# Another order of the 668 work items that two interleaved batches give to five engines

## The chip, the cores and the metric

The kernel runs on the 8 cores of one Trainium2 chip. Each core gets 2 of the 16 batch entries (called batch 0 and batch 1 below) and computes them alone; the cores exchange nothing. The time is the device time in microseconds (us) of the slowest core. The kernel before takes 490.72 us, the median of 3 runs (489.77 to 490.75).

The engines are TensorE (PE, with its weight loads PEld), VectorE (DVE), ScalarE (ACT), GpSimd (POOL) and SyncE (SP), which issues the transfers. Each has its own queue and works it off in order.

## The reference

Two layers, each with an attention and a feed-forward part whose outputs are added to the input. Cut to what matters:

```
x = L0_attn_x                                   # 16 x 512 x 128, float32
xn = layernorm(x)
x = x + L0_attn(xn) + L0_ffn(xn)
xn = layernorm(x)
x = x + L1_attn(xn) + L1_ffn(xn)

L0_attn: layernorm, q/k/v, scores + rel[:, dist], causal softmax, @ v, @ Wo, + input      (16 heads of 8)
L0_ffn:  x + MLA attention (latent of 64, rope, causal softmax); then x + MoE(4 experts, top 1)
L1_attn: log map, q times a metric (two tanh layers), scores / sqrt(8), full softmax, @ v, @ Wo, projection
L1_ffn:  32 experts of 64, sigmoid scores, best 4 of 8 groups, top 8, silu(gate) * up * weight, down; + a shared expert
```

## The kernel before

A batch has 512 tokens in four tiles of 128. There are three attentions, and each is cut in two halves of 8 heads: six units u = 0 to 5. Unit 0 and 3 are the biased causal attention of layer 0, units 1 and 2 its MLA attention, units 4 and 5 the full attention of layer 1.

The work is a list of items. An item is a small piece with a part on some of the engines:

- `mx` (one row maximum): PE multiplies queries by keys into a pair of PSUM banks (`row_max`, L570, and L584 adds the bias or the causal mask by a matmul with the identity), DVE reduces it to the negated maximum (L1124). After the last `mx` of a unit DVE splits the maxima (L1132, L1133).
- `mrow`: PE transposes the maxima (L694), ACT copies them (L926), SP stores them into the operand of the scores, `qst` (L474).
- `st` (one score tile): PE computes the transposed scores (L597); in units 0 and 3 DVE adds the bias in PSUM (L1141); ACT takes the exponential into `probs` (L939); in units 1 and 2 POOL masks the diagonal (L1440).
- `pv`: PE multiplies `probs` by the values (L623); after a group of four heads ACT or DVE copies the sum (L396, L397). `fin` transposes it (L710), and DVE divides (L1154, L1156).
- `woT`, `wo`: the output projection (L549, L554).
- a chain `c` of about 130 single steps per batch: layernorms (`ln`, `xn`, `ln1`, `xn1`), projections (`qk0` L649/L650, `v0`, `q1` L660/L661, `k1` L673/L674, `v1`), `latn`/`latT` (L667), the high and low parts of q and k (`q1hi`, `k1hi`), the gates, the metric (`hT`, `hid`, `met`, `logm`, `vT`, `qk2` L792/L793 on PE, L1003/L1005 on ACT, L1278/L1280 on DVE, L1355 on POOL), and the experts of both mixtures (`moe0` L743, `moe1` L808/L809, `glu` L1305, `comb` L1457). `down0` (L756) and `down1` (L819) are their second matmuls.

`TURNS` is a string of 668 letters. A letter names a stream (c, d, m, s, p for chain, down, row maxima, scores, values), a small one of batch 0 and a capital one of batch 1, and `both_batches` takes the next item of that stream. The order inside a stream never changes. Each engine's block is one loop over this one list, `for item in ORDER`, so the string sets the order on all engines at once. It also sets who shares buffers: `bank_places` gives every item in order the PSUM pair that was used longest ago of three (or the single bank), and an item's PE part first waits until that bank's last user has been read (`claim`). The four places of `probs` go round in the order of the `st` items.

SP follows the same list: stores of q and k parts to a scratch in HBM (L439), loads of the stacked operands `qst` and `kst` (L453), the maxima (L474). After the second unit's stack of batch 1 (`k1hi`) it issues all weights of both mixtures, eleven transfers (L413). An SP instruction that waits holds back all behind it.

In the rows of the trace buffer numbers are left out, so `qst` is that of either batch; in the rows of the order the digit at the end of a name is the batch (`nmax0`, `kst1`).

Of the kernel before, what the change touches and what calls it, by code (L numbers as in the profile page):

```python
# [74 lines left out]
def value_items(u):  # L75
# [16 lines left out]


TURNS = (
    "ccccCcCccCcCCmcmmCcmCmmccmMCmcmMMCmMCMmMCmMCmMMMssMmsmsmmpmsspsMmmMpmspMMMpmMmCMsMMssMmMsMppSSSpSSPS"
    "PsmsPmsmsMmpsmsmSpSpSSPSPpsSPsmmPmspssmPMspSMpmSSpSMMmPSmSPmsMPsMsMspsmsmpSMSPpMmSpSPSSmPsmMPssPMsps"
    "mMsMpMMpSpSMcMSScmmMmPSSPMScMPScmSSPPSScssPPcsspPcssdMCcCpMMpssdcCpdCssdcCMppsscSSpdcSdSpcdCcdcccPPS"
    "ScDCCcDSSSPDCccCcccDCPcDSSPcDSPPCPCCDDCCcCmCcccmCCCdcCCcccccCcccccccddcccmmdCdCmmdcccccmcCcCcmddmmmc"
    "dcccccCccccccdCdmmcmdccccccMMdccCMdMMcdccmCddCMMcCMDDcCCCCCCmCDCMCMCCmCDmmmDCMCCCCmsDDsMDsMspMMCCCCC"
    "CCCmsCpDsMsDsmMpmsmpmsDpsmCspsmspmsCCCCCCCCsMpMDSMpMSSDmSPSCMSPpSMPSmSDSmPSmCCCCCCCCPSPMSMSCPmMSMSMP"  # L100
    "sMPMssDMspsMspsMspssPpMssppssspspSSpSSPSSPSpSPSSPcSPSPSScPSPSDPDPCCC"
)


# [1435 lines left out]
```

## Time and profile before

| | |
|---|---|
| median of 3 runs | 490.72 us |
| the profiled execution: span of the slowest core | 486.7 us (core 4; core 0 has 486.6) |
| spans of the 8 cores | 480.4 to 486.7 us |
| mean granted TensorE clock of the cores | 0.934 to 0.953 |
| PE busy (slowest core's page) | 432.9 us, 89% |
| DVE busy | 331.4 us, 68% |
| ACT busy | 264.1 us, 54% |
| POOL busy | 137.7 us, 28% |

The span runs from the first to the last instruction of a core. The time of a run also holds what lies around that, about 4.0 us here (490.72 less 486.7); the profiled execution has no run time of its own on record, only its spans. The page speaks of core 0, and the queries of core 4, which are equal to 0.1 us. Read the engines by stage: a busy share over the whole span mixes stages with different limits.

### The profile page before, as it was taken

To read this page: it belongs to the slowest core of one execution; us is meant where nothing else is said; L and a number is where in the kernel's file an instruction comes from. 1 tells how busy PE (TensorE), PEld (TensorE's weight loads), DVE (VectorE), ACT (ScalarE), POOL (GpSimd) and SP (SyncE) were. 2 spreads that over 40 slices of the span, in tenths; PEclk is the share of its full clock that TensorE was granted. 3 is DMA by queue.
4 is the path that set the end of the run, shared out by engine and by line. 5 is a ranking of instruction groups with operands and counts; after the bars stand their busy time and mean duration, and the time that the engine had idled before them with its cause. 6 is when DMAs were issued, how large, how long until landed. Compare 5 with 4: busy or idle time off the path is not lost.

```text
span 486.6 us, 8482 instructions; the slowest of 8 cores (480.4 to 486.7 us)
## 1 busy us (share of the span) xinstructions
PE 432.9 (89%) x3082; PEld 185.9 (38%) x3082; DVE 331.4 (68%) x597; ACT 264.1 (54%) x386; POOL 137.7 (28%) x224
## 2 busy tenths in 40 slices
PE   6698868588989899999999979999999999989992
PEld 5355533333444543544444344334333323222121
DVE  3898598978787875663646367778778676676132
ACT  4653233267877775545254436412222787879972
POOL 4366550002243350200220423464343213030011
PEclk9976558879999999999999988999999999999998
DMA  7765529720503000000000451766152100000000
GB/s 197 265 195 165 163 84 289 265 68 3 121 15 67 4 1 1 2 3 0 0 1 0 134 127 57 200 205 150 34 170 84 64 4 1 2 1 2 2 22 22
DMA packets 30512, 38.81 MB, mean 80 GB/s; under 512 B 3516, under 2 KB 24896, under 8 KB 29568
## 3 DMA queue, kind: packets, MB, share of 16 engines
q1 hardware_dynamic: 29416, 37.76, 27.1%
q10 hardware_dynamic: 1056, 0.52, 0.4%
q8 instruction: 24, 0.39, 0.3%
q14 instruction: 16, 0.13, 0.1%
HBM read 27.98 MB, written 10.09 MB: 78 GB/s over the span
## 4 chain that ended last, share of the span: by engine, by line
PE 46%; issue 7%; ACT 6%; DVE 5%; POOL 3%; POOLq 0%; DVEq 0%; ACTq 0%
PE PS L623 7%; PE PS L743 5%; PE PS L819 5%; PE PS L808 4%; PE PS L756 4%; PE PS L597 4%; PE PS L809 4%; ACT probs L939 3%; PE PS L570 3%; PE PS L554 2%; DVE nmax L1124 2%; PE PS L710 1%; PE PS L549 1%; PE PS L777 1%; PE PS L745 1%
## 5 line engine op out<-in xcount | busy, mean ns | idle before, releaser
L1124 DVE TENSOR_REDUCE nmax<-PS 128x2 f32<-128x1024 f32 (+3 forms) x152 | 171.7, 1162 | 30.7 <-PE PS L584 16.6
L939 ACT ACTIVATE probs<-PS 128x1024 f32<-128x1024 f32 (+1 forms) x160 | 142.9, 940 | 56.0 <-DVE PS L1141 38.4
L570 PE MATMUL PS<-kst,qst 48*128 48x512 bf16 (+3 forms) x384 | 64.6, 356 | 14.6 <-ACT probs L939 7.6
L597 PE MATMUL PS<-qst,kst 50*128 50x512 bf16 (+3 forms) x384 | 55.9, 342 | 7.7 <-ACT probs L939 3.5
L623 PE MATMUL PS<-probs,vb 128*9 128x512 f32 (+3 forms) x512 | 55.2, 514 | 2.6 <-ACT probs L939 1.5
L1440 POOL TENSOR_SCALAR_AFFINE_SELECT probs<-probs 128x256 f32<-128x256 f32 x64 | 25.2, 407 | 83.3 <-ACT probs L939 82.7
L1141 DVE TENSOR_TENSOR PS<-PS,biasT 128x512 f32<-128x512 f32 x64 | 36.6, 623 | 11.7 <-PE PS L597 11.5
L1329 POOL TENSOR_TENSOR st<-st,const 128x4 f32<-128x4 f32 x34 | 23.6, 704 | 73.8 <-ACT zb L952 49.1
L570 PEld LDWEIGHTS PS<-kst,qst 48*128 48x128 bf16 x384 | 19.7, 98 | 54.8 <-issue 16.7
L597 PEld LDWEIGHTS PS<-qst,kst 50*128 50x128 bf16 x384 | 15.7, 95 | 57.5 <-ACT probs L939 19.9
L1457 POOL TENSOR_TENSOR t<-t,biasT 128x512 f32<-128x512 f32 x22 | 27.8, 1267 | 32.7 <-DVE t L1305 25.5
L1022 ACT ACTIVATE t<-PS 128x512 f32<-128x512 f32 x24 | 14.3, 597 | 41.7 <-PE PS L809 39.3
L808 PE MATMUL PS<-zaT,gw 128*128 128x512 f32 x64 | 33.8, 610 | 0.2
L809 PE MATMUL PS<-zaT,uw 128*128 128x512 f32 x64 | 32.7, 592 | 0.0
L743 PE MATMUL PS<-zaT,up 128*128 128x512 f32 x64 | 30.5, 599 | 0.0
L1457 POOL TENSOR_TENSOR rq<-rq,biasT 128x512 f32<-128x512 f32 x10 | 12.7, 1266 | 52.6 <-DVE rq L1305 52.6
L1305 DVE TENSOR_TENSOR t<-t,PS 128x512 f32<-128x512 f32 x24 | 16.4, 686 | 13.4 <-ACT t L1022 12.7
L623 PE MATMUL PS<-probs,va 128*9 128x512 f32 (+3 forms) x256 | 23.5, 472 | 2.0 <-ACT probs L939 1.5
L819 PE MATMUL PS<-t,dw 128*128 128x512 f32 x44 | 23.5, 623 | 0.0
L584 PE MATMUL PS<-identb,biasR 64*128 64x64 bf16 x448 | 19.8, 208 | 0.0
L584 PEld LDWEIGHTS PS<-identb,biasR 64*128 64x128 bf16 x448 | 17.2, 107 | 5.6 <-issue 2.9
L809 PEld LDWEIGHTS PS<-zaT,uw 128*128 128x128 f32 x64 | 12.2, 190 | 15.3 <-issue 15.3
(256 smaller groups left out, 597.6 us busy)
## 6 DMA issues: line engine op xcount, KB each, us to landing
biasT<-scratch_weights SPq DMA_DIRECT2D x64, 128.0 KB, 3.4
qst<-scratch_parts SPq DMA_DIRECT2D x24, 192.0 KB, 3.5
kst<-scratch_parts SPq DMA_DIRECT2D x24, 192.0 KB, 4.5
biasT<-in_rel_t SPq DMA_DIRECT2D x2, 1024.0 KB, 11.4
scratch_parts<-q SPq DMA_DIRECT2D x5, 384.0 KB, 4.2
scratch_parts<-k SPq DMA_DIRECT2D x5, 384.0 KB, 2.5
scratch_parts<-q SPq DMA_DIRECT2D x5, 256.0 KB, 3.2
scratch_parts<-k SPq DMA_DIRECT2D x5, 256.0 KB, 2.3
```

The costliest lines, as they stand in the source:

```text
L570: mm = nc.tensor.matmul(PS[:, place + i, c - keys:c], stack_of(m.qst, i)[:, s, hl // 2, qt * 128:(qt + 1) * 128], stack_of(m.kst, i)[:, s, ...
L584: mm = nc.tensor.matmul(PS[:, place + i, k0:k0 + 64], table, identb[rows, 64 * i:64 * i + 64], start=False, stop=(half == 1 and kt == near ...
L597: mm = nc.tensor.matmul(PS[:, ring + i, c:c + T - q0], stack_of(m.kst, i, ROWS + MAX_PARTS)[:, u % 2, hl // 2, kt * 128:(kt + 1) * 128], s ...
L623: mm = nc.tensor.matmul(PVT[32 * j:32 * j + DH + 1, q0:T], v[:, kt, 8 * hf + 4 * g + j, :], probs[:, tile, j % 2, c:c + T - q0], start=(kt ...
L743: nc.tensor.matmul(PS[:, r + i, :], up0[:, 2 * n + i, :], m.z2T, start=True, stop=False)
L808: nc.tensor.matmul(PS[:, r, :], gw, m.hT, start=True, stop=True)
L809: nc.tensor.matmul(PS[:, r + 1, :], uw, m.hT, start=True, stop=True).then_inc(sem["full"], 1)
L819: nc.tensor.matmul(ACC, lhs, m.hid1[p % HIDDEN], start=(n == HT), stop=(n == HT - 1))\
L939: act.activation(probs[:, n % 4, :, 0:w], PS[:, r:r + 2, 0:w], ACT.Exp, scale=1.0 if a == 0 else RSQ8).then_inc(free, 2)
L1124: dve.tensor_reduce(m.nmax[:, s, qt].rearrange("p (n i) -> p i n", i=2) [:, :, heads[0] // 2:heads[-1] // 2 + 1], PS[:, place:place + 2, 0 ...
L1141: last = dve.tensor_tensor(PS[:, r:r + 2, c:c + w], PS[:, r:r + 2, c:c + w], biasT[:, h:h + 2, 0:w], ALU.add)
L1457: pool.tensor_tensor(hidden, hidden, weights[:, place], ALU.mult).then_inc(e["weighted"], 1)
```

## The change

`TURNS` is another string; nothing else differs. 359 of the 668 turns hold another item. Most items move by one or two places. The larger moves are in the first 105 places, and between 290 and 330.

```
 TURNS = (
-    "ccccCcCccCcCCmcmmCcmCmmccmMCmcmMMCmMCMmMCmMCmMMMssMmsmsmmpmsspsMmmMpmspMMMpmMmCMsMMssMmMsMppSSSpSSPS"
...
+    "cccCccCcccCCmCmcmCcmmCcmcmmmMmmCMMMmCCMMMCsmsscmmmmCMMMssmpsmMpppmsMmMsMCMssmpssMMMMmSMppSmMSSPmSSMp"
...
 )
```

First place, DVE, from the last bias copy on. It is the beginning of both batches: `nmax0` are maxima of batch 0, `nmax1` of batch 1; L1118 and L1119 are the rope of k of batch 0, L1132 the split of a finished unit, L1141 the bias of a score tile. Before:

```order
L406 CAST biasR<-biasT 64x4x256 x2
L1124 TENSOR_REDUCE nmax0<-PS 128x2
L1124 TENSOR_REDUCE nmax0<-PS 128x2x2
L1118 TENSOR_TENSOR t10<-PS,rope 128x512
L1119 TENSOR_TENSOR t20<-PS,rope 128x512
L1124 TENSOR_REDUCE nmax0<-PS 128x2
L1124 TENSOR_REDUCE nmax1<-PS 128x2
L1124 TENSOR_REDUCE nmax0<-PS 128x2 x2
L1124 TENSOR_REDUCE nmax1<-PS 128x2
L1124 TENSOR_REDUCE nmax1<-PS 128x2x4
L1124 TENSOR_REDUCE nmax0<-PS 128x2
L1124 TENSOR_REDUCE nmax1<-PS 128x2 x2
```

Now:

```order
L406 CAST biasR<-biasT 64x4x256 x2
L1118 TENSOR_TENSOR t10<-PS,rope 128x512
L1119 TENSOR_TENSOR t20<-PS,rope 128x512
L1124 TENSOR_REDUCE nmax0<-PS 128x2x2
L1124 TENSOR_REDUCE nmax0<-PS 128x2 x3
L1124 TENSOR_REDUCE nmax1<-PS 128x2
L1124 TENSOR_REDUCE nmax0<-PS 128x2
L1124 TENSOR_REDUCE nmax0<-PS 128x2x2
L1132 CAST nmp0<-nmax0 128x8x4
L1133 TENSOR_TENSOR nmp0<-nmax0,nmp0 128x8x4
L1124 TENSOR_REDUCE nmax1<-PS 128x2
L1124 TENSOR_REDUCE nmax1<-PS 128x2x4
```

The maxima of batch 0 are taken together, and its unit 0 is complete (L1132) after 1 instead of 5 of the maxima of batch 1. In the list of items the first `st` of batch 0 goes from place 48 to 42, its second from 49 to 44, and the first `st` of batch 1 from 92 to 85.

Second place, DVE in the middle of the program: batch 0 has reached `qk2` (L1276 to L1280), and batch 1 still adds biases of its unit 3 (L1141). The difference there, and that at the layernorm of batch 1 (L1059 `xn1`) behind the first maximum of layer 1 (L1124 `nmax0`). Before:

```order
L1141 TENSOR_TENSOR PS<-PS,biasT 128x2x128
L1141 TENSOR_TENSOR PS<-PS,biasT 128x2x256
L1276 TENSOR_SCALAR t10<-t10,col 128x512
L1278 TENSOR_TENSOR rq0<-PS,t10 128x512
L1280 TENSOR_TENSOR rk0<-PS,k3 128x512
L1141 TENSOR_TENSOR PS<-PS,biasT 128x2x256
```

Now:

```order
L1141 TENSOR_TENSOR PS<-PS,biasT 128x2x128
L1276 TENSOR_SCALAR t10<-t10,col 128x512
L1278 TENSOR_TENSOR rq0<-PS,t10 128x512
L1280 TENSOR_TENSOR rk0<-PS,k3 128x512
L1141 TENSOR_TENSOR PS<-PS,biasT 128x2x256 x2
```

One score tile and one `pv` of batch 1 that stood ahead of `qk2` of batch 0 stand behind it, on PE, DVE and ACT alike. On DVE the item `glu` (L1305) now also stands between the first maximum of layer 1 and `xn1` of batch 1.

Third place, PE at the end of the program. `t21,dw1` and `t11,dw1` (L819) are the last two second matmuls of the experts, L554 with `W2,t10` the output projection of batch 0, L710 `fin`, L764 `y1`. Before:

```order
L597 MATMUL PS<-qst1,kst1 128x512 x4
L554 MATMUL PS<-W2,t10 128x128 x4
L623 MATMUL PS<-probs,vb1 9x512 x4
L597 MATMUL PS<-qst1,kst1 128x512 x2
L623 MATMUL PS<-probs,vb1 9x512 x4
L597 MATMUL PS<-qst1,kst1 128x512 x2
L819 MATMUL PS<-t21,dw1 128x512
L623 MATMUL PS<-probs,vb1 9x512 x4
L819 MATMUL PS<-t11,dw1 128x512
L710 MATMUL PS<-ident,oq 128x128 x4
L764 MATMUL PS<-ident,t21 128x128 x4
L549 MATMUL PS<-ident,za1 128x128 x4
```

Now:

```order
L597 MATMUL PS<-qst1,kst1 128x512 x4
L623 MATMUL PS<-probs,vb1 9x512 x4
L597 MATMUL PS<-qst1,kst1 128x512 x2
L554 MATMUL PS<-W2,t10 128x128 x4
L819 MATMUL PS<-t11,dw1 128x512
L597 MATMUL PS<-qst1,kst1 128x512 x2
L623 MATMUL PS<-probs,vb1 9x512 x8
L764 MATMUL PS<-ident,t21 128x128 x4
L710 MATMUL PS<-ident,oq 128x128 x4
L549 MATMUL PS<-ident,za1 128x128 x4
```

The projection of batch 0 stands two pieces later, one L819 has gone 24 places up in the list, and `y1` and `fin` have changed places.

## Rows read from the trace of the kernel before

**Rows 1.** Busy time of each engine by stage, core 4; us, busy (count).
```profile
core 4: us, PE busy (x) PEld busy (x) DVE busy (x) ACT busy (x) POOL busy (x), PEclk, DMA share, GB/s
...
20.00:100.00 80.00, 58.49 (x676) 32.98 (x676) 72.29 (x110) 32.16 (x52) 31.60 (x31) 0.75 0.64 189
100.00:160.00 60.00, 53.31 (x760) 22.38 (x761) 48.47 (x68) 45.97 (x60) 18.89 (x48) 0.97 0.23 49
160.00:280.00 120.00, 116.95 (x745) 52.96 (x744) 67.04 (x153) 62.88 (x105) 23.46 (x50) 1.00 0.06 18
280.00:300.00 20.00, 15.24 (x46) 7.97 (x45) 15.78 (x67) 7.53 (x11) 6.57 (x17) 0.74 0.25 58
300.00:440.00 140.00, 137.37 (x562) 47.25 (x564) 102.36 (x137) 73.16 (x92) 45.52 (x41) 1.00 0.31 84
440.00:470.00 30.00, 28.49 (x214) 7.62 (x214) 10.01 (x19) 28.52 (x39) 0.36 (x2) 1.00 0.00 1
```

**Rows 2.** The cores: span and mean granted clock.
```profile
core 0: 486.6 us, clock 0.934
...
core 4: 486.7 us, clock 0.934
```

**Rows 3.** What DVE waited for from 20 to 100 us: total, times, longest.
```profile
DVE nmax L1124 <- PE PS L584: 4.7, 7, 1.1
```

**Rows 4.** DVE in order of time, 40 to 53 us: start, us, what, [idle before].
```profile
40.15 0.69 DVE L1118 TENSOR_TENSOR t<-PS,rope 128x512 f32<-128x512 f32 x1 [1.47 <-PE PS L674]
...
43.33 2.35 DVE L1124 TENSOR_REDUCE nmax<-PS 128x2 f32<-128x1024 f32 x2 [0.76 <-PE PS L584]
46.34 4.95 DVE L1124 TENSOR_REDUCE nmax<-PS 128x2 f32<-128x768 f32 x5 [0.66 <-PE PS L584]
52.17 2.09 DVE L1124 TENSOR_REDUCE nmax<-PS 128x2 f32<-128x768 f32 x2 [0.89 <-PE PS L584]
```

**Rows 5.** PE in order of time, 29 to 61 us.
```profile
29.45 0.39 PE L570 MATMUL PS<-kst,qst 48*128 48x512 bf16 x2 [0.41 <-DMA kst<-scratch_parts]
...
42.40 0.61 PE L570 MATMUL PS<-kst,qst 48*128 48x512 bf16 x2 [1.74 <-DMA kst<-scratch_parts]
...
49.48 1.94 PE L667 MATMUL PS<-ident,za 128*64 128x128 f32 x8 [0.27 <-POOL za L1387]
...
60.12 0.39 PE L597 MATMUL PS<-qst,kst 50*128 50x512 bf16 x2 [0.77 <-DMA qst<-bf_rows]
```

**Rows 6.** SP's issues in order of time, 57 to 97 us.
```profile
57.37 1.44 SPq L474 DMA_DIRECT2D qst<-bf_rows  x2
...
75.14 0.71 SPq L413 DMA_DIRECT2D dw<-in_m_down_w  x1
77.48 19.13 SPq L474 DMA_DIRECT2D qst<-bf_rows  x4
```

**Rows 7.** DMA issues, 66 to 97 us: count, KB each, us to landing.
```profile
dw<-in_m_down_w SPq DMA_DIRECT2D x1, 1024.0 KB, 19.4
```

**Rows 8.** DVE, 98 to 101 us, in order of time.
```profile
98.72 2.23 DVE L1141 TENSOR_TENSOR PS<-PS,biasT 128x512 f32<-128x512 f32 x4 [0.50 <-PE PS L597]
```

**Rows 9.** Maxima on DVE by form, whole span: count, busy us, mean ns.
```profile
L1124 DVE TENSOR_REDUCE nmax<-PS 128x2 f32<-128x1024 f32 x96 | 114.7, 1220 | 21.1 <-PE PS L570 13.4 <-PE PS L584 7.1
...
L1124 DVE TENSOR_REDUCE nmax<-PS 128x2 f32<-128x768 f32 x32 | 29.8, 949 | 5.3 <-PE PS L584 4.7 <-PE PS L597 0.5
```

**Rows 10.** Core 4 in order of time, 264 to 286 us: ACT, PE, DVE.
```profile
265.53 0.61 ACT L1003 ACTIVATE k<-PS 128x512 bf16<-128x512 f32 x1
...
283.27 0.39 PE L570 MATMUL PS<-kst,qst 48*128 48x512 bf16 x2 [2.31 <-DMA kst<-scratch_parts]
...
284.92 1.10 DVE L1059 TENSOR_SCALAR xn<-xt,mv,st 128x128 f32<-128x128 f32 x4
```

**Rows 11.** Core 0, what PE waited for from 270 to 300 us.
```profile
PE PS L549 <- DVE xn L1059: 2.1, 1, 2.1
```

**Rows 12.** Core 4 in order of time, the end: ACT, then PE.
```profile
468.21 0.31 ACT L952 ACTIVATE zb<-za 128x127 f32<-128x127 f32 x1 [0.54 <-DVE za L1172]
...
471.45 1.04 PE L623 MATMUL PS<-probs,vb 128*9 128x512 f32 x8 [0.88 <-ACT probs L939]
```

More of the change, by code:

```diff
@@ L94 @@
 TURNS = (
[L95 to L101, printed above, removed]
+    "cccCccCcccCCmCmcmCcmmCcmcmmmMmmCMMMmCCMMMCsmsscmmmmCMMMssmpsmMpppmsMmMsMCMssmpssMMMMmSMppSmMSSPmSSMp"
+    "PMssPmmMsmpsmsPsSmppSSSSPspSPmsPmsmpsMPsmsSpmSMpSmMMSPpSmPSsMmPsMsMspsmsmpSMSPMpSSpmSPmSPsMmPssPMsps"
+    "mMMspMpMSSpMcSMScmPMPmMSmScMSPScmSSSPPcSssPPcsspPcssdMCcMCpMdsscpdCpsCsdCcppMsCscSSpdcSSdpPcdcdccSSP"
+    "cCSScDCPDSDcCccCccPDcCcSDcSPSPDPCPCCDDCCCcmcCccCCCmdCccCcCccccccccdccccdmcmdCdCmmdcccmcccmcCcCmccddc"
+    "mmcccCcdccccccdCdmmcccdmMdccMcccCdMMcMdccCmdCdcMMMDCDcCCmCCCCCDCCMMCDCmmCmmDCCCMCCmsDMDMssDMCspMCCCC"
+    "CCCmspCDsMsDsmpMsmpmsmDpspmssmspCmsCCCCCCCCMspMCDSMpMSSDmSPSMSPpSMPSmSDmSPSmCCCCCCCPCSPMSDMSPmMSCMPS"
+    "MsMsPMsMspsspMsMspsPspsspMpssspsSpSSpDSPSSPSSPSpSPcSPSPSSPScDSPPCPCC"
 )
```

## The prediction

> **What bounds the kernel now.** I read the busy time by stage first, then the cores, then what VectorE and TensorE waited for in the stages where TensorE is not full, then those waits one by one in order of time, and last the end. From 20 to 100 us VectorE is busy for 72.29 of 80 us, TensorE for 58.49, and its granted clock is 0.75, a mixture of its two levels, 1.2 and 2.4 GHz, after stretches in which it had idled [rows 1]. There the row maxima on VectorE (1.22 us for 1024 columns, 0.95 us for 768 [rows 9]) set the pace. From 160 to 280 us and from 300 to 440 us TensorE is busy for 116.95 of 120 and 137.37 of 140 us at full clock: it is the bound, and whatever is won or lost ahead of these stages is carried through them to the end. Between them, from 280 to 300 us, it is busy for 15.24 us only, at a clock of 0.74. From 440 to 470 us ScalarE is as full as TensorE, 28.52 and 28.49 of 30 us [rows 1]. Cores 0 and 4 are the slowest, with 486.6 and 486.7 us and the lowest clock [rows 2]; the sum is made for core 4.
>
> **What the change can and can't do.** No instruction is added or removed, and the work of each engine is the same. The orders meet again at place 103 to 105 and keep close to each other until about 290. So the early part can only win or lose VectorE's idle time: 80 less 72.29, so 7.7 us, of which 4.7 us in 7 waits are waits of a maximum for TensorE's bias matmuls [rows 1, 3].
>
> **Early part, up to 55 us.** The waits that I can place are 1.47, 0.76, 0.66 and 0.89 us [rows 4].
> - 1.47 us: the rope of k waits for L674, whose PSUM pair was that of `q1` of batch 1. Now that pair is one that an old maximum used, and k's projection can follow q's at once: this wait goes. But `v0` of batch 1 now stands behind the first maximum of batch 0, which waits for its stack until 29.45 us [rows 5]. In the trace VectorE had its second maximum right behind the first; now two projections of about 1 us each lie between, and what hangs on `v0` comes about 0.9 to 1.4 us later. I set the two against each other: 0, and -0.35 us at worst.
> - 0.76 us: the first maximum of batch 1 waited for its stack until 42.40 us, with TensorE idle for 1.74 us [rows 5]. Now two more maxima of batch 0 stand ahead of it: the wait is covered. 0.66 us was `v1` of batch 0 ahead of the maxima on TensorE; it has moved 17 places back: gone. 0.89 us is `latT`, which waits at 49.48 us for GpSimd and then takes 1.94 us at the low clock [rows 5]. VectorE would reach it earlier now, by what it has won, so this wait grows by as much as the others shrink, unless the maxima ahead of it last longer; there stand one maximum of 1.22 us more of batch 0 and the split. I count it as unchanged at one end and gone at the other.
> Together 0.76 + 0.66 = 1.4 us won by 55 us, between 1.1 and 2.9 us (less 0.35; plus 1.47).
> - The maxima of unit 0 of batch 0 are stored after the stack of unit 1 and ahead of `q1hi` of batch 1, instead of at 57.37 us. From that issue to the first score tile 2.75 us passed (60.12 less 57.37 [rows 5, 6]). The scores should start at about 55 us instead of 60.12 us.
>
> **The limit at the first score tile of batch 1.** SP issued the last weights at 75.14 us, and they took 19.4 us, to 94.5 us; the maxima of batch 1 were issued behind them, at 77.48 us [rows 6, 7]. Before, batch 1's first score tile came only when VectorE had done its bias at 98.72 us [rows 8], so nothing waited for them. Now that tile stands 7 places earlier, with four maxima of batch 1 behind it that stood ahead: 1.22 + 0.95 + 0.95 + 1.22 us, and 0.37 us for their split, 4.7 us. Without a wait VectorE would be there at 98.72 - 4.7 - 1.4 = 92.6 us. TensorE works in order, so if the maxima have not landed, the tile holds back all behind it. By the row of 2.75 us they would be there at 80.2 us, by the last weights at 94.5 us. I take 92, since the rows are small and only a part of the last weights is ahead of them, and `k1hi` and with it the weights may come a microsecond later; then the wait is just covered, and 1.4 us stay. By 94.5 + 1 us plus 0.4 us to the bias VectorE goes on at 95.9 us, and the 4.7 us behind it end at 100.6 us: 1.9 us lost. So this part is worth +1.4, with ends of -1.9 and +7.7 us won (all idle time).
>
> The Trainium skill, DMA: Bandwidth & Descriptors, section Queues, rings and completion order, says that on each DMA engine the descriptors of a ring are consumed in ring order. By that rule the maxima come out behind the weights, not after 2.75 us; no group here has their own landing, and the sum by the rule would be the first rival's.
>
> **Middle.** `qk2` of batch 0 stands ahead of one score tile and one `pv` of batch 1. On TensorE that is 2.2 us at most, on ScalarE L1003 stood right behind two exponentials at 265.53 us. Its parts go through GpSimd and two transfers to the stack, for which TensorE waited 2.31 us, until 283.27 us [rows 10]. If L1003 comes 1 to 2 us earlier, this wait shrinks by that. But behind it stands `hT` of batch 1, which needs `xn1`, at 284.92 us behind a maximum of 1.22 us [rows 10]; `xn1` has its own chain from `y0`. On core 0 TensorE did not wait for the stack at all, but 2.1 us for `xn1` [rows 11]. So core 4 can win 1.2 less 0.7 us for the `glu` that is now ahead of `xn1` to 1.2 us, and core 0 nothing or loses 0.7 us. On the other side `xn1` of batch 0 now stands behind a relu pair and four bias adds, some 4 us, and `hT` behind 5 us more of TensorE's work; up to `gate1` the items ahead are the same again (place 313), and the logarithm's chain has about 7 us to spare there. I cost that at nothing; if the cover fails it is at most 2 us. The value: 0.4 us won, between -2 and +1.2.
>
> **End.** The projection of batch 0 stands one score tile and one `pv` later, 1.4 us of TensorE's work. ScalarE, full from 440 us on, waited 0.54 us for its result [rows 12] ahead of the last two exponentials; one of them is now ahead of the squares. By lengths the last exponential ends 0.3 us later; before, TensorE waited 0.88 us for it at 471.45 us [rows 12]. The L819 that has gone up 24 places is 1 us of work in a stage where TensorE has 1.5 of 30 us left [rows 1]. `y1` ahead of `fin` puts VectorE's add ahead of `fin`, but not on the path to the last `woT`, which waited for it anyway. Together 0.2 us lost, between 0 and 1.
>
> **Sum.** 486.7 - 1.4 - 0.4 + 0.2 = 485.1 us of span, and with the 4.0 us around it 489.1 us, against a median of 490.72 us.
>
> **The rivals.**
> 1. *The maxima of batch 1 are late* (slower). Place: the first score tile of batch 1, price 1.9 us as worked out, and it decides as soon as they land after 93.4 us in place of 92. For it: 19.4 us for the weights in front. Against it: in the trace the issue of 8 KB comes 2 us after the last megabyte's and must not wait for all of it. 486.7 + 1.9 - 0.4 + 0.2 + 4.0 = 492.4 us.
> 2. *The early stage loses much more idle time.* Earlier scores give ScalarE and TensorE work while VectorE is the bound, and the maxima move to where TensorE is. For it: 32.16 of 80 us on ScalarE and 58.49 on TensorE in that stage [rows 1]. Against it: the limit at the first tile of batch 1. Half of the 7.7 us and the other terms: 486.7 - 3.9 - 0.2 + 4.0 = 486.6 us; all of it 482.8 us. The Trainium skill, Perfetto Trace Analysis, section Optimization Strategy, says that interleaving regimes with different most-contended engines can improve a kernel. By that rule this rival would be the likely one; the trace agrees that there are two such regimes.
> 3. *Nothing comes through.* The work is the same, and a win ahead of 105 us is given back at the next wait for a transfer or for ScalarE (from 100 to 160 us no engine is over 53.31 of 60 us [rows 1], so none is the bound alone). 490.7 us.
>
> **How the numbers follow.** Forecast (487.5 to 490.2 us) 0.40, first rival 0.25, second 0.15, third 0.20. No change means within 0.2%, 489.7 to 491.7 us, about what a measurement of this kernel can tell. The forecast gives 0.32 to faster and 0.08 to same, the second rival 0.15 to faster, the third 0.15 to same and 0.05 to slower: faster 0.47, same 0.23, slower 0.30. The range, 485.0 to 493.0 us, leaves out the far half of the second rival and a middle or clock that goes wrong by more than 2 us.
>
> **What would show it.** In the profile of the changed kernel: the first L597 at about 55 us; VectorE's waits for L584 from 20 to 100 us down by about 1.4 us; batch 1's first score tile (L597) without a wait for the store of the maxima (a wait there of over 1 us is the first rival); TensorE's wait for the stack near 281 us shorter, and that for `xn1` not longer; the last exponential and the last `pv` at most 1 us further from the end. I am wrong if TensorE's idle time from 100 to 160 us takes up the win, or if the clock from 20 to 100 us differs by more than 0.03.

## The result: 2.2% slower, where 0.3% faster was forecast

The changed kernel takes 501.06 us, the median of 4 runs (499.48 to 502.33). The kernel before, beside it, takes 490.25 us (488.73 to 490.75). The ratio is 1.0224, with a 95% interval of 1.0194 to 1.0255: 9.5 to 12.5 us slower. The forecast was 489.1 us and its range ended at 493.0 us, so both the sign and the range were missed. The first rival named a mechanism that did occur, but its 492.4 us were too few as well.

The slowest core of the profiled execution is now core 7. In before it was core 4, with 486.7 us and a clock of 0.934 [rows 2]. Spans and mean granted clocks after:

```profile
core 4: 494.9 us, clock 0.917
...
core 7: 499.3 us, clock 0.917
```

### The profile page after: what moved, and what is told of

Read it like the earlier page. It is cut to its first block, busy times and chain, and to the rows that moved or that the text cites. A ratio compares the mean times of both kernels' runs of the same rounds, so it can differ in the third digit from the quotient of the medians.

```text
span 499.3 us, 8484 instructions; the slowest of 8 cores (494.0 to 499.3 us)
## 1 busy us (share of the span) xinstructions
PE 436.1 (87%) x3082; PEld 186.8 (37%) x3082; DVE 329.4 (66%) x597; ACT 266.3 (53%) x386; POOL 137.7 (28%) x224
## 4 chain that ended last, share of the span: by engine, by line
PE 55%; DVE 3%; ACT 3%; DMA 2%; issue 1%; SPq 0%; POOL 0%; POOLq 0%; DVEq 0%; ACTq 0%
PE PS L623 8%; PE PS L819 6%; PE PS L808 6%; PE PS L756 6%; PE PS L743 5%; PE PS L809 5%; PE PS L597 4%; PE PS L570 4%; PE PS L554 3%; PE PS L710 2%; PE PS L549 1%; DVE nmax L1124 1%; DMA qst<-bf_rows 1%; PE PS L777 1%; PE PS L745 1%
## 5 line engine op out<-in xcount | busy, mean ns | idle before, releaser
L1124 DVE TENSOR_REDUCE nmax<-PS 128x2 f32<-128x1024 f32 (+3 forms) x152 | 172.0, 1161 | 37.5 <-PE PS L584 17.4
L939 ACT ACTIVATE probs<-PS 128x1024 f32<-128x1024 f32 (+1 forms) x160 | 144.5, 938 | 66.3 <-DVE PS L1141 31.7
L570 PE MATMUL PS<-kst,qst 48*128 48x512 bf16 (+3 forms) x384 | 64.2, 355 | 14.7 <-DVE nmax L1124 7.1
L623 PE MATMUL PS<-probs,vb 128*9 128x512 f32 (+3 forms) x512 | 56.4, 527 | 2.3 <-ACT probs L939 1.9
L1141 DVE TENSOR_TENSOR PS<-PS,biasT 128x512 f32<-128x512 f32 x64 | 37.0, 625 | 20.2 <-PE PS L597 19.5
L570 PEld LDWEIGHTS PS<-kst,qst 48*128 48x128 bf16 x384 | 19.4, 97 | 63.1 <-issue 25.6
L623 PE MATMUL PS<-probs,va 128*9 128x512 f32 (+3 forms) x256 | 25.4, 508 | 0.4 <-ACT probs L939 0.4
L1305 DVE TENSOR_TENSOR t<-t,PS 128x512 f32<-128x512 f32 x24 | 16.5, 686 | 12.3 <-ACT t L1022 10.3
L819 PE MATMUL PS<-t,dw 128*128 128x512 f32 x44 | 23.4, 621 | 0.8 <-POOL t L1457 0.8
L1154 DVE RECIPROCAL rcp<-PS 128x16 f32<-128x16 f32 x24 | 6.1, 254 | 22.3 <-PE PS L710 21.6
L584 PE MATMUL PS<-identb,biasR 64*128 64x64 bf16 x448 | 18.3, 203 | 0.0
L584 PEld LDWEIGHTS PS<-identb,biasR 64*128 64x128 bf16 x448 | 16.3, 105 | 4.4 <-issue 1.5
```

The source lines that it names most:

```text
L570: mm = nc.tensor.matmul(PS[:, place + i, c - keys:c], stack_of(m.qst, i)[:, s, hl // 2, qt * 128:(qt + 1) * 128], stack_of(m.kst, i)[:, s, ...
L584: mm = nc.tensor.matmul(PS[:, place + i, k0:k0 + 64], table, identb[rows, 64 * i:64 * i + 64], start=False, stop=(half == 1 and kt == near ...
L623: mm = nc.tensor.matmul(PVT[32 * j:32 * j + DH + 1, q0:T], v[:, kt, 8 * hf + 4 * g + j, :], probs[:, tile, j % 2, c:c + T - q0], start=(kt ...
L819: nc.tensor.matmul(ACC, lhs, m.hid1[p % HIDDEN], start=(n == HT), stop=(n == HT - 1))\
L939: act.activation(probs[:, n % 4, :, 0:w], PS[:, r:r + 2, 0:w], ACT.Exp, scale=1.0 if a == 0 else RSQ8).then_inc(free, 2)
L1124: dve.tensor_reduce(m.nmax[:, s, qt].rearrange("p (n i) -> p i n", i=2) [:, :, heads[0] // 2:heads[-1] // 2 + 1], PS[:, place:place + 2, 0 ...
```

## The profile after, beside the rows of before

Core 4 by stage, to be laid beside [rows 1]; busy us (count) of PE, PEld, DVE, ACT and POOL, then the granted clock, the DMA share and GB/s.

```profile
20.00:100.00 80.00, 62.83 (x638) 34.35 (x638) 69.11 (x103) 33.28 (x54) 30.37 (x31) 0.63 0.68 196
100.00:160.00 60.00, 51.38 (x712) 21.97 (x708) 47.14 (x68) 44.25 (x57) 16.50 (x42) 0.95 0.19 41
280.00:300.00 20.00, 16.36 (x61) 8.85 (x60) 11.43 (x51) 7.18 (x11) 6.66 (x17) 0.83 0.38 94
440.00:470.00 30.00, 25.86 (x190) 6.13 (x190) 12.12 (x17) 26.50 (x30) 0.00 (x0) 1.00 0.01 2
```

From 20 to 100 us VectorE idles for 10.9 us, where it idled for 7.7. TensorE is busy for longer (62.83 against 58.49 us), with fewer matmuls done (638 against 676), because its clock is 0.63 in place of 0.75. That is the first thing to see: a busy share that rises while less is done is a slower clock. What VectorE of core 4 waited for there (total, times, longest):

```profile
DVE nmax L1124 <- PE PS L584: 3.5, 4, 1.6
DVE PS L1141 <- PE PS L584: 2.2, 1, 2.2
DVE rcp L1154 <- PE PS L710: 1.5, 1, 1.5
DVE nmax L1124 <- PE PS L554: 1.4, 1, 1.4
```

The first of these is the row of [rows 3], down from 4.7 us in 7 waits. The forecast was that VectorE's waits for L584 would fall by about 1.4 us; but the second row is one of them too, so together they are 5.7 us and have grown by 1.0. The last three rows are new. In order of time on VectorE of core 4, to be laid beside [rows 4]:

```profile
41.76 7.46 DVE L1124 TENSOR_REDUCE nmax<-PS 128x4 f32<-128x1024 f32 x7
...
54.46 3.22 DVE L1124 TENSOR_REDUCE nmax<-PS 128x2 f32<-128x768 f32 x3 [1.56 <-PE PS L584]
59.89 0.70 DVE L1141 TENSOR_TENSOR PS<-PS,biasT 128x512 f32<-128x512 f32 x1 [2.20 <-PE PS L584]
...
64.85 2.35 DVE L1124 TENSOR_REDUCE nmax<-PS 128x2 f32<-128x1024 f32 x2 [1.39 <-PE PS L554]
```

Seven maxima run without a gap, and the waits of 0.76 and 0.66 us are gone. Behind them the wait for `latT` has grown from 0.89 to 1.56 us, the first score tile waits for k's projection of batch 1 (2.20 us), and a maximum waits for `v1` of batch 0 (1.39 us), which was put there from 17 places ahead. The scores of batch 0 start earlier, but not at the 55 us of the forecast: k's projection of batch 1 (L673) stands ahead of them on TensorE. Core 4 again:

```profile
57.28 0.61 PE L597 MATMUL PS<-qst,kst 50*128 50x512 bf16 x1
```

The place of the first rival, on core 7: TensorE, then SP's issues.

```profile
93.41 0.31 PE L584 MATMUL PS<-identb,causal 64*128 64x64 bf16 x4
100.01 0.61 PE L597 MATMUL PS<-qst,kst 50*128 50x512 bf16 x2 [6.30 <-DMA qst<-bf_rows]
```

```profile
79.33 0.76 SPq L413 DMA_DIRECT2D dw<-in_m_down_w  x1
83.69 1.30 SPq L474 DMA_DIRECT2D qst<-bf_rows  x2
```

TensorE reaches batch 1's first score tile at 93.7 us and stands there until the maxima have landed, 16.3 us after their issue. In [rows 5, 6] the same store of batch 0 took 2.75 us to its first use. Seven of the 8 cores wait there, cores 1 to 7: 4.2, 4.6, 4.0, 1.2, 1.1, 0.5 and 6.3 us.

## How the experiments were read

The parts cost less than 1% each, and single cores differ by 5 us in one execution. Two measures are used. One is the ratio to the kernel before, on the same chip, with its interval; microseconds are worked out from it with 490.6 us. The other is a landmark: all orders have the same work ahead of the 25th exponential (L939, place 112 or so), so its start, averaged over the 8 cores of the profiled execution, says what happened up to there. It is one execution for each kernel: the changed kernel and s1 have the same order up to place 103 and differ by 1.3 us, so differences of that size are not read. With the low clock (the microseconds at 1.2 GHz from 20 us to that landmark, mean of 8 cores):

| order of the first 103 places | 25th exponential | at 1.2 GHz |
|---|---|---|
| that of before: mean of 9 kernels, before, s2 to s4, r6 to r8, r10 and r12 (lowest, highest) | 115.1 us (114.8, 115.7) | 45.8 us |
| the changed kernel | 118.7 us | 58.5 us |
| s1, its first 103 places alone | 120.0 us | 67.0 us |
| r9, with half of the weights later | 118.4 us | 63.6 us |
| r11, with v0 ahead of the first maximum | 117.3 us | 60.6 us |
| r5, with all weights later | 116.9 us | 58.0 us |
| f1, s1 with doubled L570 | 117.2 us | 33.3 us |
| f2, before with doubled L570 | 117.2 us | 38.8 us |

## Four pieces of the order, one at a time

The string was cut at places where both orders have given out the same items. OLD is the string of before, NEW the changed one.

```
s1  -TURNS = OLD   +TURNS = NEW[0:103]   + OLD[103:668]
s2  -TURNS = OLD   +TURNS = OLD[0:103]   + NEW[103:278] + OLD[278:668]
s3  -TURNS = OLD   +TURNS = OLD[0:278]   + NEW[278:585] + OLD[585:668]
s4  -TURNS = OLD   +TURNS = OLD[0:585]   + NEW[585:668]
```

**s1.** 

> Turns 0 to 102 are those of the changed kernel, the rest those of the kernel before. Theory A (the first 103 places hold the largest loss, by the maxima of batch 1 that land late in front of its first score tile): 4 to 6 us slower than before, 494.5 to 496.5 us, and the first score tile of batch 1 waits 1 to 6 us for them. Rival B (the loss near 125 us comes from the order behind place 103): less than 2 us slower.

Measured: 1.0052 (1.0031 to 1.0072), 2.6 us slower. Both theories had the sign; the size lies between them. In this profile the landmark is 4.9 us late, more than the mean of the runs, so a single profile overstates the piece. Only two of its cores wait for the maxima of batch 1 (core 4 for 4.34 us, core 6 for 3.56 us), and the core with the latest landmark, core 1 with 122.6 us, is not one of them. So theory A's cause can't be the whole of it.

**s2.** 

> Turns 103 to 277 are those of the changed kernel, the rest those of the kernel before. Theory A: no change within 1 us (490 to 491.5 us), since what is lost by 140 us comes from the places ahead. Rival B: 2.5 us slower, the step that the exponentials of the changed kernel show between 125 and 135 us.

Measured: 1.0094 (1.0063 to 1.0125), 4.6 us slower. Theory A is refuted. The largest loss of all sits where all but six of the 175 items move by at most three places, one by 8 and five by 4 or 5, and where the prediction had put nothing. Core 3 of this kernel, TensorE, and the stretch around it:

```profile
127.50 0.41 PE L570 MATMUL PS<-kst,qst 48*128 48x512 bf16 x2 [1.80 <-DMA kst<-scratch_parts]
...
125.00:135.00 10.00, 7.97 (x74) 3.13 (x70) 5.14 (x8) 4.51 (x6) 2.75 (x7) 0.66 0.49 102
```

The first maximum of unit 2 of batch 1 had gone from place 140 to 137. It arrives ahead of its stack and waits for 1.80 us. Then the clock is 0.66 over the 10 us, and 74 matmuls are done. The same core and stretch in before:

```profile
125.00:135.00 10.00, 9.37 (x150) 4.43 (x151) 8.39 (x13) 7.02 (x10) 4.52 (x12) 1.00 0.37 83
```

The wait is on all 8 cores of s2, 1.09 to 1.80 us; the clock falls to 1.2 GHz behind it on five, cores 2 to 6. These have spans of 487.7 to 494.8 us (mean 491.7), the other three of 484.9 to 489.7 us (mean 487.6). The cover was used up already in before, where core 4 waits at the same matmul:

```profile
125.82 0.39 PE L570 MATMUL PS<-kst,qst 48*128 48x512 bf16 x2 [0.46 <-DMA kst<-scratch_parts]
```

**s3.** 

> Turns 278 to 584 are those of the changed kernel, the rest those of the kernel before. Theory A: the step of 2.5 us that the changed kernel shows between 285 and 310 us is made by the order there: 2 to 3.5 us slower, 492.5 to 494 us. Rival B: the step is only the delay of what came late from ahead, so this order alone is within 1 us of before, or wins the 0.4 us that the prediction gave it.

Measured: 1.0019 (1.0001 to 1.0036), 0.9 us slower. The expectation's 2 to 3.5 us were too many, and nothing was won either.

**s4.** 

> Turns 585 to 667 are those of the changed kernel, the rest those of the kernel before. Theory A: the last exponentials come 2.3 us later (their lag grows from 9.7 to 12.0 us between 437 and 473 us in the changed kernel): 2 to 2.5 us slower, 492.5 to 493.5 us. Rival B: 0.2 us slower, as the prediction had it, and the lag comes with the load from ahead.

Measured: 1.0046 (1.0032 to 1.0061), 2.3 us slower: theory A. The prediction had 0.2 us.

The four pieces make 2.6 + 4.6 + 0.9 + 2.3 = 10.4 us, the whole change 11.0 us. Within the intervals of the ratios the loss is additive, and each piece can be studied alone.

## Inside the pieces

An item is written below as its kind, the batch as `a` or `b`, the unit and its further numbers: `mxb.2,3(0)` is a row maximum of batch 1, unit 2.

**r7**, s2 with one item put back:

```
 s2, places 136 to 141
-sta.1,1,1,1  mxb.2,3(0)  finb.0,1  sta.1,1,0,2  mxa.2,2(6)  sta.1,1,1,2
+sta.1,1,1,1  finb.0,1  sta.1,1,0,2  mxa.2,2(6)  mxb.2,3(0)  sta.1,1,1,2
```

> Turns 103 to 277 of the changed kernel, the rest of the kernel before, but the first maximum of unit 2 of batch 1 is put back three places, from 137 to 140, where it stood. Theory A (it waits 1.1 to 1.8 us for its stack, everything behind it waits too, and on some cores the clock falls for 3 to 7 us): the wait is under 0.5 us again, no low clock between 117 and 160 us, and 2.5 to 3.5 us of the 4.6 us come back: 491.5 to 492.5 us. Rival B (many small shifts make the loss): less than 1 us comes back, 494 to 495 us.

Measured: 1.0045 (1.0029 to 1.0062), so of 4.6 us 2.4 came back: a little under theory A's 2.5 to 3.5 us, far over rival B's. Core 3 again:

```profile
128.26 0.39 PE L570 MATMUL PS<-kst,qst 48*128 48x512 bf16 x2 [0.67 <-DMA kst<-scratch_parts]
...
125.00:135.00 10.00, 8.62 (x134) 3.78 (x130) 8.61 (x12) 7.56 (x11) 3.89 (x11) 1.00 0.57 118
```

On the 8 cores the wait was 1.1 to 1.8 us in s2 and is at most 0.8 us here; the low clock between 117 and 160 us (3.4 us in the mean, up to 6.8) is gone on all. One item three places too early cost 2.4 us, with intervals that leave 1 to 4 us: 1.0 us of wait in the mean of the cores. That the rest is the clock that fell behind it fits, but no run separates the two. The other 2.2 us of this piece were not taken apart; the largest move in it, `finb.0,0` from place 122 to 114, was not tested.

**r5 and r6**, the eleven weight transfers issued later, in s1 and in before:

```
                 elif kind == "k1hi":
...
-                    if b == BATCHES - 1:
-                        load(MOE0, "moe0_in")
-                        load(LAYER1_WEIGHTS, "layer1_in")
...
                     load_stack(b, item[2] + 2, 2)
+                    if (b, item[2]) == (BATCHES - 1, 0):
+                        load(MOE0, "moe0_in")
+                        load(LAYER1_WEIGHTS, "layer1_in")
```

> Turns 0 to 102 of the changed kernel, the rest of the kernel before, and the eleven weight transfers are issued only behind the stack of unit 2 of batch 1 (some 50 us later, ahead of their first use). Theory A (the maxima of batch 1 land late because the weights are in front of them): TensorE's wait of up to 6 us ahead of the first score tile of batch 1 is gone, and the first 103 turns alone are 1 to 3 us faster than with the early weights, 490 to 491.5 us. Rival B (they are late because they are issued late, at 84.6 instead of 77.5 us): the wait stays within 1 us of what it was, and the time at 492.5 to 493.5 us.

> The kernel before with the weights issued behind the stack of unit 2 of batch 1, as a control. Theory A: nothing waited for them or for what stood behind them, so no change, 489.5 to 491.5 us. Rival B (the weights slow the transfers of the stacks and of the maxima beside them in the kernel before too): 1 us or more faster.

Measured: 1.0379 (1.033 to 1.0427) and 1.0356 (1.0317 to 1.0395). As tests of the time both failed, for a reason that I had made: the next stack now stood behind the weights. r6, core 4, SP and then TensorE:

```profile
128.00 0.47 SPq L413 DMA_DIRECT2D dw<-in_m_down_w  x1
128.58 1.19 SPq L453 DMA_DIRECT2D qst<-scratch_parts  x2
```

```profile
150.18 0.61 PE L570 MATMUL PS<-kst,qst 48*128 48x512 bf16 x2 [15.90 <-issue]
```

The transfers of a stack land in 3.8 and 4.9 us by the median over the changed kernel; behind 6 MB of weights its first use came 21.6 us after the issue. The profile names only "issue" as what ended the wait of 15.90 us; that it was the stack is read from what L570 multiplies and from the place of its transfers behind the weights. The Trainium skill, DMA: Bandwidth & Descriptors, section Queues, rings and completion order, says that each DMA engine takes descriptors in ring order; these rows and the 16.3 us of core 7 agree. Up to 140 us r5 can still be read: TensorE's wait for the maxima is gone on all cores, and the landmark is at 116.9 us, against 120.0 us in s1 and 115.1 us in before.

**r9 and r10**, only the six transfers of layer 1 (3.7 of 6 MB) later, where SP and the transfers idle:

```
                     if b == BATCHES - 1:
                         load(MOE0, "moe0_in")
-                        load(LAYER1_WEIGHTS, "layer1_in")
...
                     load_max(b, item[2])
+                    if (b, item[2]) == (BATCHES - 1, 2):
+                        load(LAYER1_WEIGHTS, "layer1_in")
```

> Turns 0 to 102 of the changed kernel, the rest of the kernel before; of the eleven weight transfers the six of layer 1 (3.7 of 6 MB) are issued only behind the maxima of unit 2 of batch 1, near 176 us, where SP and the transfers are idle, 70 us ahead of their first use. Theory A (the maxima of batch 1 land late behind the weights): TensorE's wait ahead of the first score tile of batch 1 falls from up to 4.3 us to under 1 us, the 25th exponential comes 2 to 3 us earlier than with all weights early (5.3 us later than before becomes 2 to 3 us), and the time is 490.5 to 492 us in place of 493.1 us. Rival B (the late issue of the maxima makes the wait, the weights do not): the time stays within 0.5 us of 493.1 us.

> The kernel before with the same later issue of the six weight transfers of layer 1, as a control. Theory A: nothing waited for anything behind the weights there, so no change within 0.7 us. Rival B (the megabytes slow the stacks beside them in the kernel before too): 1 us or more faster.

Measured: r9 1.0070 (1.0047 to 1.0093), r10 1.0014 (0.9991 to 1.0038). In r9 no core waits for the maxima any more, so the wait was made by the weights. But the time is that of s1 within the intervals: theory A holds for the wait and falls for the time. The low clock in r9 is still 63.6 us. r10 shows no change, as its theory A said; the interval reaches to 1.9 us.

**r11**, s1 with the second and third of these back in place:

```
-... qk0b  mxa.0,3(0)  v0b  mxa.0,3(2) ...
+... qk0b  v0b  mxa.0,3(0)  mxa.0,3(2) ...
```

> Turns 0 to 102 of the changed kernel, the rest of the kernel before, but v0 of batch 1 is put back ahead of the first maximum (turns 12 and 13 exchanged). Theory A (the pair of projections of v0 between the first and the second maximum opens VectorE's gap of 0.7 to 3.2 us near 35 us, of which the kernel before has 0.2 to 0.7): 1 us of the 2.5 us comes back, 491.5 to 492.5 us, and VectorE takes the first three maxima without a gap over 0.7 us between them. Rival B (the gap is covered by the waits behind it, the weights and the stacks set the pace): no change from 493.1 us.

Measured: 1.0059 (1.0041 to 1.0077). The time did not move from that of s1: rival B. VectorE's gap did close (it is busy for 9.3 of the 10 us from 30 us on, mean of the cores, against 7.7 in s1), and the landmark is 2.7 us earlier, but r11 was profiled in an execution shorter than its median (492.6 against 494.0 us) and s1 in a longer one (495.5 against 493.3 us).

**f1 and f2**, more work for TensorE in the early stage, in s1 and in before. Each L570 of units 0 and 1 is issued twice, the second pass overwrites the first with the same numbers:

```
-                    for i in range(2):
+                    for i, twice in ((0, 1), (1, 1), (0, 0), (1, 0)) if u < 2 else ((0, 0), (1, 0)):
...
-                                              stack_of(m.kst, i)[:, s, hl // 2, 0:keys], start=True, stop=(a == 2))
+                                              stack_of(m.kst, i)[:, s, hl // 2, 0:keys], start=True, stop=(a == 2 or twice == 1))
```

> Turns 0 to 102 of the changed kernel, the rest of the kernel before, and each row maximum of units 0 and 1 issues its L570 matmuls twice (the second pass overwrites the first). It is more work for TensorE, some 15 us of it up to 120 us, but it idles less. Theory C (the early loss of the new order is lost clock: over all profiles so far the 25th exponential comes at 105.7 us + 0.21 times the microseconds at 1.2 GHz, and the order itself adds nothing): the low clock up to 115 us falls from 60 to 67 us to under 50 us, and the 25th exponential comes no later than 119 us in spite of the added work, so the time is at or below 494 us. Rival D (the low clock only accompanies the waits, and the new order loses by them): the added work on TensorE delays VectorE's maxima further, the 25th exponential at 122 us or later, 496 us or more.

> The kernel before with the same doubled L570 matmuls in units 0 and 1, as the control. Theory C: low clock falls from 45 to under 35 us, the 25th exponential stays at 115 us or comes up to 2 us earlier, 489 to 491.5 us. Rival D: 2 us or more slower.

Measured: f1 1.0068 (1.0041 to 1.0095), f2 1.0047 (1.0029 to 1.0064). Core 4 of before, s1, f1 and f2 in this order, from 20 to 115 us; to be seen are the counts of PE and the clock (the third number from the end):

```profile
20.00:115.00 95.00, 71.33 (x836) 37.26 (x836) 83.85 (x125) 43.38 (x66) 34.76 (x39) 0.77 0.55 164
```

```profile
20.00:115.00 95.00, 72.04 (x762) 37.70 (x764) 78.92 (x120) 41.69 (x65) 31.07 (x32) 0.68 0.56 165
```

```profile
20.00:115.00 95.00, 73.74 (x910) 40.75 (x910) 80.58 (x121) 43.59 (x67) 31.66 (x36) 0.84 0.55 165
```

```profile
20.00:115.00 95.00, 77.29 (x920) 42.20 (x920) 81.23 (x123) 42.42 (x65) 34.01 (x38) 0.78 0.56 164
```

With the added work the new order has its landmark at 117.2 us, 2.8 us earlier than s1 without it: theory C asked for 119 us or less, rival D for 122 us or more. Against the changed kernel, which has the same early order, it is 1.5 us. The old order loses 2.1 us by the same work, and there rival D's numbers held and not theory C's: 2.3 us slower, a low clock of 38.8 us where under 35 was expected, and a landmark that came later. The clock it gained did not pay for the work. Both orders then meet at 117.2 us, though not at the same low clock: f1 has 5.5 us less of it than f2, and by the 0.21 us of theory C should be 1.2 us ahead. On that reckoning the lost clock explains most of what the early order costs up to the landmark, and about a microsecond may be the order's own. The whole times decide nothing: f1 stands to f2 as 1.0021 to 1, s1 to before as 1.0052 to 1, and the intervals of the two overlap; f1 itself is not faster than s1.

**f4**, before with qk2 of batch 0 two places earlier:

```
 places 324 to 328
-stb.3,1,1,1  stb.3,1,0,2  pvb.3,1,0  qk2a
+stb.3,1,1,1  qk2a  stb.3,1,0,2  pvb.3,1,0
```

> The kernel before with qk2 of batch 0 put two places earlier (327 to 325), ahead of a score tile and a pv of batch 1, and nothing else. Theory A (the prediction's step: TensorE's wait for the stack of layer 1 near 283 us shrinks by 1.2 us, and what follows is unchanged): on the cores that wait 1 to 2.3 us for the stack that wait falls by 1 us or more; 0.5 to 1 us faster. Rival B (the wait for xn at L549 behind it grows by what is won): the waits together stay as they are, no change.

Measured: 0.9989 (0.9972 to 1.0006), 0.5 us faster with no change inside the interval, so the time does not decide between theory A and rival B; the waits lie between them. Core 4 of f4, to be laid beside the waits of 2.31 us for the stack and 1.09 us for `xn` in before [rows 10]:

```profile
288.35 1.09 PE L549 MATMUL PS<-ident,xn 128*128 128x128 f32 x4 [2.14 <-DVE xn L1059]
```

In before six cores wait for the stack, in f4 one (core 0, 1.07 us). About half of it comes back at `xn`: on core 4 3.40 us of waits became 2.14 us. This is the row of core 0 in before, 2.1 us [rows 11], now on the seven other cores. In the changed kernel, core 4:

```profile
291.74 0.63 PE L549 MATMUL PS<-ident,xn 128*128 128x128 f32 x4 [2.28 <-DVE xn L1059]
...
310.82 1.12 PE L819 MATMUL PS<-t,dw 128*128 128x512 f32 x2 [0.81 <-POOL t L1457]
```

The second row is what the rest of the middle adds: the shared expert's second matmul waits for GpSimd's combine. s3 has that wait on all 8 cores, 0.6 to 2.2 us, before on none, f4 a shorter one on two (0.36 and 0.23 us). So the step of qk2 did shorten the waits at its place, and other moves of the same piece added some; that these took back what it won was not tested alone.

**r8, r12 and f3**, the end. r8 moves one item of before (to one place behind where the changed kernel has it), r12 another, f3 takes the places 585 to 617 of the changed kernel:

```
r8   -... stb.5,0,1,1  pvb.5,0,0 ... stb.5,1,1,3  down1b.14  pvb.5,1,3
     +... stb.5,0,1,1  down1b.14  pvb.5,0,0 ... stb.5,1,1,3  pvb.5,1,3
r12  -mrowb.5  sta.5,1,0,1  sta.5,1,1,1  fina.5,0
     +sta.5,1,0,1  sta.5,1,1,1  fina.5,0  mrowb.5
f3   -TURNS = OLD   +TURNS = OLD[0:585] + NEW[585:618] + OLD[618:668]
```

> The kernel before, with one item moved: the second matmul pair of tile 14 of batch 1 (L819, 1.1 us on TensorE) from place 661 to 638, as the changed kernel has it. Theory A (at 661 it lay in the wait for the last exponentials, at 638 it delays them): 1 us slower, 491.3 to 491.8 us, and the wait of TensorE for the last exponentials grows by 0.5 to 1.1 us. Rival B (TensorE has room among the exponentials, the loss at the end is made by the maxima of batch 1's unit 5 that are stored three places later): no change.

> The kernel before, with one item moved: the maxima of unit 5 of batch 1 are transposed and stored three places later (622 to 625), as the changed kernel has it. Theory A (the first score tile that needs them then waits 0.8 us for their landing, and ScalarE, full there, loses it): 0.7 to 1 us slower than before. Rival B (the wait is covered): no change; then the rest of the loss at the end is in the places 585 to 618.

> Turns 585 to 617 of the changed kernel, all others those of the kernel before. The last 83 turns cost 2.1 to 2.7 us, of which the moved L819 at 638 made 0.8 to 1.5 us and the maxima stored later nothing. Theory A (the rest is here: L819 of tile 13 put 17 places earlier and four score tiles put ahead of maxima, after which TensorE waits for the maxima's landing and for VectorE): 1 to 1.5 us slower than before. Rival B (the loss is behind 618): no change.

Measured: r8 1.0031 (1.0012 to 1.0049), 1.5 us slower; r12 0.9993 (0.9969 to 1.0016), no change; f3 1.0009 (0.9987 to 1.0031), no change that can be told. The last `pv` on core 3, in before and in r8:

```profile
466.07 1.04 PE L623 MATMUL PS<-probs,vb 128*9 128x512 f32 x8 [0.88 <-ACT probs L939]
```

```profile
470.48 1.04 PE L623 MATMUL PS<-probs,vb 128*9 128x512 f32 x8 [1.94 <-ACT probs L939]
```

The wait for the last exponentials grows by 1.06 us, on all 8 cores from 0.88 to 1.93 or 1.94 us, which is about the length of the item's pair of matmuls: at its old place it lay inside the wait, and at its new one it stood among the scores that feed ScalarE. s4, which moves all of the end, has on the same core both a wait for the maxima, which r12 was made to show and does not have on any core, and a last one of 1.46 us:

```profile
452.09 0.39 PE L597 MATMUL PS<-qst,kst 50*128 50x512 bf16 x2 [0.78 <-DMA qst<-bf_rows]
...
472.55 1.04 PE L623 MATMUL PS<-probs,vb 128*9 128x512 f32 x8 [1.46 <-ACT probs L939]
```

On all 8 cores of s4 the two waits are 0.77 to 0.82 and 1.46 or 1.47 us. f3 has a wait for maxima of 0.63 to 0.65 us near 435 us on all 8 cores and is not slower beyond its interval. About 0.8 us of the end's 2.3 us lies in combinations that no single move showed.

## Why the prediction was wrong, point by point

By the pieces, the forecast of 489.1 us missed by 4.0 us in the first 103 places (1.4 us won against 2.6 lost), by 4.6 us from 103 to 277 (nothing against 4.6 lost), by 1.3 us in the middle and by 2.1 us at the end.

- **"The orders meet again at place 103 to 105 and keep close to each other until about 290. So the early part can only win or lose VectorE's idle time".** This is the step that failed worst. Staying close was priced at nothing, and s2 puts it at 4.6 us, more than a third of the loss. I had looked at the large moves; the costly one that was found was of three places, past a wait for a transfer that before already had (0.46 us at 125.82 us), and of which [rows 5] show relatives of 0.41 and 1.74 us. The covers of the waits ought to have been listed, not the distances.
- **Early, 1.4 us won.** The waits of 1.47, 0.76 and 0.66 us did go, and the first exponential came 2.5 us earlier in the mean. But the sum took waits away without asking what is late next at each. New ones of 2.20, 1.39 and 1.5 us took their place on core 4. The 0.35 us at worst for `v0` was too small (a gap of 0.67 us on core 4, and of 2.3 to 3.2 us on six other cores), though by the time of r11 it was not on the path. The first score tile came at 57.28 us and not at 55. Measured: 2.6 us lost; the range's end was 1.9 us.
- **The clock.** The sum went by durations at a clock of 0.75. A clock that differs by more than 0.03 was named as what would make it wrong, and it was 0.63 on core 4, but it had no price. Over 14 profiles, 112 cores, the landmark lies at 105.7 us plus 0.21 us for each microsecond at 1.2 GHz, and with that the order of the first 103 places adds less than 0.1 us. These are the profiles without f1, f2, f3 and f4. A fit is no cause; f1 and f2 make it likely, as they bring both orders to the same 117.2 us. It is not settled, since the doubled matmuls fill waits as well as raise the clock, and since f2 came out against theory C.
- **The limit at batch 1's first score tile.** The place and the cause were right, and so was the point from which it decides (93.4 us; TensorE of core 7 was there at 93.7). The 92 us for the landing was wrong: the tile started at 96.7 to 100.0 us on the seven cores that waited, as SP issued the maxima at 83.19 to 87.43 us on these cores and not near 77.5 us, and as they came out behind the weights. The weights themselves were allowed one microsecond of delay for `k1hi`; it stands 8 places later, and on core 4 their last transfer was issued 4.2 us later (79.36 against 75.14 us). The choice of 92 us over the end of 95.5 us was the wrong one. r9, in which no core has this wait, and s1, in which only two have it, show that it is not what the time hangs on by itself.
- **Middle, 0.4 us won.** qk2's step was right in part: the stack wait went, core 0 gained nothing, and the pair of waits shrank by 1.26 us (I had up to 1.2). But the wait for `xn`, which was to be no longer, grew from 1.09 to 2.14 us. What I costed at nothing, the other moves of 278 to 585, cost some 1.4 us if f4's 0.5 us, which is inside its interval, is taken as won: 0.9 us lost in all, inside the term's range.
- **End, 0.2 us lost, at most 1.** The L819 that went up 24 places was dismissed as 1 us of work where TensorE has 1.5 of 30 us left. r8 measured 1.5 us. That stage with two full engines had no room for it, and I did not see that the same item had been free at its old place: it filled the front of a wait of 1.94 us, of which [rows 12] show the 0.88 us that were left.
- **The first rival** had its mechanism confirmed in the trace and refuted as what makes the time. The second did not occur. The rule of the Trainium skill, Perfetto Trace Analysis, section Optimization Strategy, would have made it the likely one; no run here shows a gain from it. The third, that wins are given back, describes the early part best.

What stays open: why the new early order keeps TensorE at 1.2 GHz for 12 to 21 us more, the second half of s2, and 0.8 us of the end. Much of the first lies between 70 and 90 us, where the mean granted clock of the 8 cores is 0.87 in before, 0.64 in the changed kernel and 0.54 in s1. No kernel tried is faster than before beyond its interval; f4 comes nearest.

## What to carry to other kernels

A reordering is priced by its covers: for each wait that is short now, list the items that hide it, and look at every one that moves, if only by three places. A wait taken away is worth little before it is known what is late next, and an item taken out of the shadow of a wait into a full stage can cost its whole length. A transfer of a few KB that must be fast has to be issued ahead of megabytes of weights, or the weights have to go where nothing is behind them. And where an engine's clock changes with its waits, count the low clock beside the waits: here the whole early stage followed it more closely than any single wait.

## What the hardware showed that I had not expected

- **A wait can cost more than its length.** 1.80 us of waiting was followed by a clock of 0.66 over 10 us in s2, against 1.00 with a wait of 0.67 us in r7. It is not so each time: three cores of s2 waited for 1.09, 1.56 and 1.26 us and kept a clock of 1.00. The Trainium skill, TensorE: Matmul & The Clock Gate, section HAM oscillation — how this bites in real kernels, describes waits for transfers that take the clock down to 1.2 GHz each time anew; the other five cores of s2 agree, these three don't.
- **Added matmuls can be nearly free.** Between 20 and 115 us core 4 did 910 matmuls in f1 and 762 in s1, the doubled ones among them, and TensorE was busy for 73.74 against 72.04 us, at 0.84 and 0.68 of the clock. In the old order 920 against 836 took 77.29 against 71.33 us, at 0.78 and 0.77.
- **A level between the two.** In the profile of every experiment, whichever order ran, pairs of neighbouring cores were granted 0.81 near 300 us or soon after, some for 15 us and some one to three times for 3 to 9 us. In r5 and r6, which run some 17 us late there, it comes near 320 us. Core 2 of s1, a stretch of 12 us in it, with TensorE full:

```profile
310.00:322.00 12.00, 12.00 (x32) 4.47 (x31) 8.26 (x11) 2.65 (x5) 5.92 (x7) 0.81 0.83 200
```

The profile of before has no such stretch, and neither has that of the changed kernel. So nothing behind 300 us was compared by landmarks. Whether the executions of before beside the experiments had it is not on record; the ratios are taken against these.
